# Second sharpening of a graph kernel: 6 rounds over rows and 7 over candidates, with the eighth candidate tested against the threshold found

**Profiler page.** How to read it: one execution, slowest core, us unless ns; L and a number is a source line. 1 busy time by engine, 2 the same in 40 slices (tenths; PEclk the granted TensorE clock), 3 DMA queues, 4 the chain that set the end, 5 groups by cost and what they waited for, 6 DMA issues and landing times. The chain is left out here.

```text
span 2545.7 us, 30847 instructions
## 1 busy us (share of the span) xinstructions
PE 1802.9 (71%) x10790; PEld 1065.3 (42%) x10802; DVE 1748.6 (69%) x4093; ACT 1026.8 (40%) x1298; POOL 146.5 (6%) x178
## 2 busy tenths in 40 slices
PE   3968888885676978898599875290744433099998
PEld 2658878884233433343244454150322211044443
DVE  4668999985654589882333289999999973921441
ACT  2568989885662222322211251441605220311220
POOL 1000000000000121111011010000000002100000
PEclk9979999997888989999799987595866767599999
DMA  6610111113110013346855212220402227100001
GB/s 213 248 59 26 25 29 25 25 29 116 59 42 31 17 39 70 79 91 141 150 163 148 78 19 46 37 50 0 81 13 54 40 50 246 69 17 1 1 1 67
DMA packets 249046, 171.42 MB, mean 67 GB/s; under 512 B 195032, under 2 KB 216408, under 8 KB 245720
## 3 DMA queue, kind: packets, MB, share of 16 engines
q1 hardware_dynamic: 233520, 142.72, 21.1%
q0 software_dynamic: 10960, 25.70, 4.2%
q10 hardware_dynamic: 4448, 1.57, 0.3%
HBM read 77.03 MB, written 50.99 MB: 50 GB/s over the span
## 5 line engine op out<-in xcount | busy, mean ns | idle before, releaser
L1243 PE MATMUL xo_ps_s<-xs,yT_hi_s 128*128 128x512 f16 x1024 | 238.7, 394 | 274.0 <-DMA yT_hi_s<-y_hi_s 274.0
L586 PE MATMUL acc<-VB,A 128*128 x2048 | 376.5, 254 | 75.7 <-DVE off L553 73.4
L586 PE MATMUL acc<-VB,off 128*128 x2048 | 374.7, 255 | 0.0
L461 ACT ACTIVATE step<-A,d_step 128x1024 bf16<-128x1024 f32 x256 | 275.0, 1141 | 36.9 <-DVE A L551 36.0
L1243 PEld LDWEIGHTS xo_ps_s<-xs,yT_hi_s 128*128 128x128 f16 x1024 | 102.6, 101 | 403.8 <-issue 241.9
L586 PEld LDWEIGHTS acc<-VB,A 128*128 128x128 bf16 x2048 | 206.8, 101 | 92.8 <-issue 54.9
L586 PEld LDWEIGHTS acc<-VB,off 128*128 128x128 bf16 x2048 | 203.4, 99 | 2.8
L1511 DVE SCALAR_TENSOR_TENSOR work_s<-AT,mid_i_s 128x2048 f16<-128x2048 f32 x84 | 192.9, 2346 | 0.0
L1064 PE MATMUL o_ps_l<-n_x,M 128*128 128x512 f16 x512 | 112.8, 384 | 106.0 <-ACTq L1070 106.0
L551 DVE TENSOR_TENSOR A<-step,AT 128x2048 bf16<-128x2048 bf16 x128 | 156.0, 1219 | 31.2 <-ACT step L461 31.2
L553 DVE TENSOR_TENSOR off<-AT,A 128x2048 bf16<-128x2048 bf16 x128 | 156.8, 1225 | 4.4
(11 more groups left out here) (380 smaller groups left out, 3230.0 us busy)
## 6 DMA issues: line engine op xcount, KB each, us to landing
adj_rows<-in_adj SPq DMA_DIRECT2D x16, 1024.0 KB, 5.5
adj<-adj_rows SPq DMA_DIRECT2D x16, 512.0 KB, 2.9
A<-s_rows SPq DMA_DIRECT2D x8, 1024.0 KB, 6.9
AT<-adj POOLq DMA_DIRECT2D x16, 512.0 KB, 4.6
enc<-num SPq DMA_DIRECT2D x16, 260.0 KB, 4.6
enc_in<-enc SPq DMA_DIRECT2D x16, 260.0 KB, 2.7
A<-in_x SPq DMA_DIRECT2D x4, 1024.0 KB, 12.8
xs<-in_x SPq DMA_DIRECT2D x1, 4096.0 KB, 16.4
```

The lines of the kernel that those rows point to most:

```text
L461: nc.scalar.activation(step[:, k % 2, e, :], s_bc[:, b, half * HALF:(half + 1) * HALF], ACT.Sigmoid, bias=keep["d_step"][:, bass.ds(h * NT ...
L586: return nc.tensor.matmul(acc[j][:, g, :], (on, off)[g][:, (2 * i + k) % SLOTS, e, bass.ts(j, P)], VB[:, h % 2, 4 * i + 2 * k + e, g].rear ...
L1243: nc.tensor.matmul(o_ps[b][:], yT_hi[:, b, k, :], x[:, k, :], start=(k == 0 and s == 0), stop=False)
```

**Timings so far.**

| | before |
|---|---|
| time, median of 3 runs | 2543.24 us (2543.17 to 2545.43) |
| profiled execution, its time | 2547.53 us |
| profiled execution, its span | 2545.7 us |
| TensorE (PE) busy | 1802.9 us, 71% |
| VectorE (DVE) busy | 1748.6 us, 69% |
| ScalarE (ACT) busy | 1026.8 us, 40% |
| mean granted TensorE clock | 0.865 of full speed |

**Computes.**

```python
def _adj_from_feats(Xa, W1, W2, W3):
    logits = (Xa @ W1) @ W2 @ (Xa @ W3).T          # 2048 x 2048
    order = jnp.argsort(-logits, axis=1)
    vals = jnp.take_along_axis(logits, order, axis=1)
    csum = jnp.cumsum(jax.nn.softmax(vals, axis=1), axis=1)
    k_i = jnp.sum(csum < 0.9, axis=1) + 1
    keep = jnp.arange(n)[None, :] < k_i[:, None]
    ...                                             # the rest of the row to -inf
    return jax.nn.softmax(masked, axis=1)

for s in range(2):
    A = _adj_from_feats(Xa, W1, W2, W3)
    Xf = R @ Xf
    Xa = A @ Xa
    Z = Z + (Xf @ U1s[s] + Xa @ U2s[s])
```

**Change tried.** The second sharpening does 6 rounds over rows (7 before) and 7 over candidates (9 before); the first sharpening keeps its 7. ScalarE's share of the seventh wide round goes. The test of the eighth candidates stands behind the search in both sharpenings: it compares the largest eighth candidate with the threshold found (`top_end`), where it was compared with the lower end of the first bracket (`low`).

```diff
-WIDE_ROUNDS, NEAR_ROUNDS = (0, 7), (7, 9)
+WIDE_ROUNDS, NEAR_ROUNDS = (0, 6), (7, 7)
...
                 if q:
                     side(2)
-                sums(6)
                 side(2, early)
                 following(2)
...
                         if j == 1:
                             following(G - 1)
-                    do(v.tensor_reduce(eighth[:], C.rearrange("p g (s e) -> p g s e", e=8)[:, :, :, 7], AX.X, ALU.max))
-                    do(v.tensor_tensor(eighth[:], eighth[:], low, ALU.subtract))
-                    do(v.tensor_tensor(worst[:], worst[:], eighth[:], ALU.max))
                     do(v.tensor_tensor(F_high[:], Zq, W[:], ALU.subtract))
...
                 do(v.tensor_tensor(top_end[:], start[:], cut[:], ALU.max))
+                do(v.tensor_reduce(eighth[:], C.rearrange("p g (s e) -> p g s e", e=8)[:, :, :, 7], AX.X, ALU.max))
+                do(v.tensor_tensor(eighth[:], eighth[:], top_end[:], ALU.is_ge))
+                do(v.tensor_tensor(worst[:], worst[:], eighth[:], ALU.max))
                 if direct:
-                    do(v.tensor_reduce(eighth[:], C.rearrange("p g (s e) -> p g s e", e=8)[:, :, :, 7], AX.X, ALU.max))
-                    do(v.tensor_tensor(eighth[:], eighth[:], top_end[:], ALU.is_ge))
-                    do(v.tensor_tensor(worst[:], worst[:], eighth[:], ALU.max))
                     following(2)
                     before(3)
```

**After the run.** New time over old: 1.509, so slower.

| | before | after |
|---|---|---|
| time, median | 2543.43 us (2543.17 to 2545.43, 4 runs) | 3842.55 us (3831.66 to 3846.85, 4 runs) |
| ratio, 95% interval | | 1.509 (1.506 to 1.512) |
| profiled execution, its span | 2545.7 us | 3838.6 us |
| TensorE busy | 1802.9 us, 71% | 2070.6 us, 54% |
| VectorE busy | 1748.6 us, 69% | 2880.2 us, 75% |

What follows compares the result with a forecast made beforehand. VectorE was taken to bound the second sharpening, busy 48.51 of 50 us in a stretch. Wide rounds 31.9 us plus candidate rounds 18.7 us gave 50.6 us: 2543.2 - 50.6 = 2492.6 us, 8 times in 10 between 2488 and 2498.

Steps and rivals of the forecast that it cites:

- the full method: Second sharpening's fallback with 21 rounds, called if one segment's eighth candidate is at or above the threshold; slower given 0.05.
- the wider first bracket: Second sharpening: first bracket now twice as wide, so an eighth candidate might reach the threshold; strongest way to the slow side.
- the slow side: Whole second sharpening sent to 21 x 16 passes shared by two engines, estimated 394 us, kernel 2890 us or more; chance 0.05.
- the wide rounds: Second sharpening: one of seven rounds over whole rows removed in each of four tile groups, 4 x 7.98 = 31.9 us.
- the candidate rounds: Second sharpening: two of nine rounds over candidates removed in each of four tile groups, 8 x 2.34 = 18.7 us.
- no other engine takes any of it back: Next group's fourth-tile logits, wanted 8 us earlier, fit what is left; a wait of 0 to 3 us a group at most.
- the moved test costs nothing: Test of the eighth candidates, three short operations before and after the move: no time of its own.

**Why the prediction was wrong.**

**The step that failed: the full method was left out of the sum.** The forecast gave it a chance of 5 in 100, because it asked only whether one of two safeguards would call it. In fact the changed kernel does the whole second sharpening twice, once short and once in full, and that is the main cause of its 3842.6 us: in its trace 1374.1 us pass from the end of the short search to the next stage, where 31.4 us passed before. With the result of one safeguard left out (the mass test, which asks whether the values kept of a row sum to 0.9 of it), the same kernel took 2494.5 us beside 2547.4 us of the kernel before.

**The wrong safeguard was weighed.** The forecast looked at the safeguard that the diff moves, the eighth candidate of a segment, and asked only whether the wider first bracket would trip it. It does not: with the mass test's result left out this test was in force and the full method did not run, and with the eighth-candidate test's own result left out the kernel still took 3838.1 us. With 6 rounds over rows but 9 over candidates both tests passed, and the kernel took 2512.5 us. Whether the test in its old place would have passed with 6 rounds over rows, no run shows. The flag was set by the mass test, a line that the diff does not touch. Every round halves the bracket around a row's threshold; three rounds fewer leave the last bracket 8 times as wide. The final step sums only the eight largest values from its upper end down, and in at least one row these do not reach the threshold. That such a distance alone is enough was shown by the kernel before, with all its 7 and 9 rounds, but the last bracket's upper end set 7 to 8 of its widths above the threshold: 3891.4 us, one run. A bracket twice as wide, made by 6 and 9 rounds, still passes; one four times as wide does not, made by 7 and 7 rounds (3873.0 us) or by 6 and 8 (3850.3 us, one run). The short rows themselves were not read out; that they are short follows from which runs set the flag.

**The size of the slow side was too small as well.** It was told as 2890 us "or more", from 394 us for 21 x 16 passes over a row shared by two engines. The full method shares nothing there: all 336 passes are VectorE's, 825.7 us, more than twice the estimate. Around them come the small operations of 21 rounds, which in this code work on one or two columns at a time (changed kernel, VectorE by line, 2076 to 3425 us: busy, mean ns):

```profile
L1903 DVE SCALAR_TENSOR_TENSOR kept_s1full<-AT,mid_i_s1full 128x2048 f16<-128x2048 f32 x336 | 825.7, 2459 | 0.3
L1910 DVE TENSOR_SCALAR rise_s1full<-F_s1full,T_s1full,step_s1full 128x1 f32<-128x1 f32 x336 | 80.0, 294 | 0.1
L1916 DVE TENSOR_SCALAR mid_i_s1full<-rise_s1full,low_s1full,step_s1full 128x1 int32<-128x1 f32 x320 | 76.9, 297 | 0.0
L1921 DVE TENSOR_TENSOR low_s1full<-low_s1full,rise_s1full 128x2 f32<-128x2 f32 x164 | 51.7, 315 | 0.0
```

The next windows of the changed kernel are the search of the full method's first group of tiles, and the stretch behind it, in which the second group's search begins. The third is the whole from the end of the quick search to the next stage (columns: window, length, busy PE, PEld, DVE, ACT, POOL, granted clock, DMA share, GB/s):

```profile
2111.68:2354.00 242.32, 3.22 (x8) 0.88 (x6) 241.53 (x408) 0.00 (x0) 0.00 (x0) 0.51 0.00 0
2354.00:2460.00 106.00, 44.44 (x223) 20.87 (x224) 85.03 (x116) 37.03 (x32) 35.99 (x9) 0.66 0.01 3
```

```profile
2059.00:3433.00 1374.00, 288.47 (x1470) 134.55 (x1468) 1179.51 (x1881) 177.55 (x163) 183.62 (x50) 0.60 0.02 7
```

VectorE is busy for 1179.5 of the 1374 us, so it is mostly its own work that was priced too low. The other 194.5 us it is idle, mostly for these (us in total, times, longest):

```profile
DVE y L2497 <- DMA n_term<-za: 94.9, 1, 94.9
DVE peak_s1full L1894 <- PE lg_ps_s1full L1762: 39.2, 8, 5.9
DVE in_cut_s1full L2030 <- POOL AT L1869: 23.1, 4, 10.4
```

The first is the last group's product and its transfers, the second the logits, the third GpSimd's share of the tiles. In the first search VectorE works 241.5 of 242.3 us and TensorE 3.2 us, and ScalarE, GpSimd and DMA do nothing. In the kernel before, TensorE was busy for 310.2 of the 634 us of the quick search (1474 to 2108 us). The low mean clock of the changed kernel, 0.774, goes with this: in the first full search the granted clock was 0.51, the lower of its levels (1.2 GHz), with TensorE busy 3.2 us, and the same kernel without the full method had a mean of 0.869.

**What held: the gain of the shorter search.** The forecast was 31.9 us for the wide rounds and 18.7 us for the candidate rounds, together 50.6 us. In the changed kernel's own trace the search ends 49.4 us earlier, and with the full method kept away by leaving out the mass test the kernel gained 2547.4 - 2494.5 = 52.9 us (ratio 0.9787, 0.9768 to 0.9807). With 9 candidate rounds and 6 wide ones it gained 34.8 us, against 31.9 us forecast, within the spread of the runs beside it. The claim that no other engine takes any of it back also held: with the full method kept away VectorE waited 20.4 us for logits and 20.0 us for transposed rows in that stage, beside 21.7 and 19.7 us before.

**What held: the moved test costs nothing.** It is three short operations a group in either place, 0.38, 0.16 and 0.16 us before and after. The change moves it in the second sharpening alone; in the first it stood behind the search already, and compared with the threshold found.

What would have raised the right question was in the code: the mass test and the step over eight values stand behind the search that the change shortens, and what narrows their bracket is the sum of both round counts, 13 where it was 16.

**What to carry to other kernels.**

When a change takes precision from a search that has a fallback, list every test that can call the fallback, also those outside the diff, and ask of each what it needs: here one needed few values in a segment, the other needed eight values to span the last bracket. The price of the fallback has to be read off its own code, which engine does its passes and what runs beside them, since it stands in no trace in which it did not run; here 49 us were gained and 1343 us called. Where a margin is unknown, the rounds are better taken away one by one: on these inputs one round over rows less than before was worth 35 us, and each kernel with two or three rounds less took about 1300 us more.

**What the runs showed of the hardware.**

In the full method VectorE's passes are slower on the average, 2459 ns beside 2346 ns in the quick one, at the same shape. The timeline of VectorE, 2400 to 2520 us of the changed kernel, and then that of GpSimd (POOL):

```profile
2418.41 6.14 DVE L1903 SCALAR_TENSOR_TENSOR kept_s1full<-AT,mid_i_s1full 128x2048 f16<-128x2048 f32 x1
2427.75 6.17 DVE L1903 SCALAR_TENSOR_TENSOR kept_s1full<-AT,mid_i_s1full 128x2048 f16<-128x2048 f32 x1
```

```profile
2417.55 4.86 POOL L1874 TENSOR_TENSOR y_lo_s1full<-AT,y_hi_s1full 128x2048 f16<-128x2048 f32 x1 [8.51 <-ACT y_hi_s1full L1815]
2427.68 4.09 POOL L1874 TENSOR_TENSOR y_lo_s1full<-AT,y_hi_s1full 128x2048 f16<-128x2048 f32 x1 [5.28 <-ACT y_hi_s1full L1815]
```

A pass that starts while GpSimd subtracts two tiles in SBUF takes 6.14 and 6.17 us instead of 2.35 us. In the second pair the excess, 6.17 - 2.35 = 3.82 us, is nearly the 2427.68 + 4.09 - 2427.75 = 4.02 us that GpSimd still had to go; in the first it is 3.79 us, with 4.00 us to go. The Trainium skill, page "SBUF — State Buffer", section "Who interferes with whom", says that a VectorE instruction with two SBUF inputs contends with a GpSimd instruction that reads SBUF. These rows agree with it. Over the 336 passes it is small: they take 825.7 - 336 x 2.346 = 37.4 us more than at the quick method's mean, and about 29 us of that lies in 16 passes, six of 6.1 to 6.2 us and ten of 3.0 us. The others have a mean of 2374 ns; why they too are a little longer, no run shows.
